# Five more zero products at the start, ScalarE's channel copy ahead of its statistics, batch 2's routing in one piece, and a last tile with its epsilon as a column

## The diff under test

Five things move. TensorE gets five more products of zero rows between the second and third filter block. In the slot of unit 3, ScalarE copies both channel turns before its statistics of the third norm (`squares3`), where one copy came before and one after. In the slot of unit 2, VectorE makes the second half of batch 2's routing directly after the first, where it came after three of the eight row scalings. The last tile is put in the first 128 columns of its bank, and VectorE writes sqrt(128 epsilon) in the column behind; ScalarE squares 129 columns, so that their sum holds epsilon, and GpSimd leaves out its addition for that tile. VectorE, not ScalarE, multiplies that tile by the reciprocal root.

```diff
--- before.py
+++ after.py
@@ -351,6 +351,7 @@
         gate_done, up_done, silu_done, h_done = (sem(n) for n in ("gate_done", "up_done", "silu_done", "h_done"))
         scaled, y_ready, summed = sem("scaled"), sem("y_ready"), sem("summed")
         squared, pool_ve, pool_rs, normed = sem("squared"), sem("pool_ve"), sem("pool_rs"), sem("normed")
+        eps_set, last_normed = sem("eps_set"), sem("last_normed")
         driven, scanned, turned, subbed = sem("driven"), sem("scanned"), sem("turned"), sem("subbed")
         z_ready, z_added = sem("z_ready"), sem("z_added")
         meant3, squared3, pool_ve3, pool_rs3, normed3 = sem("meant3"), sem("squared3"), sem("pool_ve3"), sem("pool_rs3"), sem("normed3")
@@ -634,14 +635,15 @@
                 routed_gate(n)
                 routed_up(n)
 
-            def tile_rows(target, n, t):
+            def tile_rows(target, n, t, place=None):
 
                 l, at = n // GROUPS, slice(t * P, (t + 1) * P)
-                mm(target[:, at], h_shared[n % 2][:, at], w_out[l][:, 0], start=True, stop=False)
+                place = at if place is None else place
+                mm(target[:, place], h_shared[n % 2][:, at], w_out[l][:, 0], start=True, stop=False)
                 for e in range(EXPERTS):
                     if t == 0:
                         pe.wait_ge(scaled, EXPERTS * n + e + 1)
-                    last_ = mm(target[:, at], hs[(EXPERTS * n + e) % 16][:, at], w_out[l][:, 1 + e], start=False,
+                    last_ = mm(target[:, place], hs[(EXPERTS * n + e) % 16][:, at], w_out[l][:, 1 + e], start=False,
                                stop=(e == EXPERTS - 1))
                 return last_
 
@@ -669,8 +671,10 @@
                 pe.wait_ge(normed3, GROUPS)
                 pe.wait_ge(h_done, 2 * LAST + 1)
                 for part in range(PARTS):
+                    if part:
+                        pe.wait_ge(eps_set, 1)
                     for t in range(PART_AT[part], PART_AT[part + 1]):
-                        last_ = tile_rows(last_y[part], LAST, t)
+                        last_ = tile_rows(last_y[part], LAST, t, slice((t - PART_AT[part]) * P, (t - PART_AT[part] + 1) * P))
                     last_.then_inc(y_ready, 1)
 
             def slot(n):
@@ -722,6 +726,7 @@
             pe.wait_ge(fwd_made, 1)
             filter_block(0)
             filter_block(1)
+            keep_running(5)
             pe.wait_ge(fwd_made, 4)
             filter_block(2)
             filter_block(3)
@@ -922,16 +927,20 @@
                 if part == 0:
                     act.wait_ge(pool_ve, LAST - 1)
                 for t in range(PART_AT[part], PART_AT[part + 1]):
-                    last_ = run(tile(LAST, t), last_y[part][:, t * P:(t + 1) * P], ACT.Square, scale=ROOT_P,
-                                accum_out=ssq[LAST % 2][:, t:t + 1])
+                    if part == 0:
+                        target, source = tile(LAST, t), last_y[0][:, t * P:(t + 1) * P]
+                    else:
+                        target, source = drive[0][0][:, 0:P + 1], last_y[1][:, 0:P + 1]
+                    last_ = run(target, source, ACT.Square, scale=ROOT_P, accum_out=ssq[LAST % 2][:, t:t + 1])
                 last_.then_inc(squared, 1)
 
-            def last_normalise(part):
-
-                act.wait_ge(pool_rs, LAST + part + 1)
-                for t in range(PART_AT[part], PART_AT[part + 1]):
-                    last_ = run(tile(LAST, t), last_y[part][:, t * P:(t + 1) * P], ACT.Copy, scale=rs[LAST % 2][:, t:t + 1])
-                last_.then_inc(normed, 1)
+            def last_normalise(tiles_):
+
+                act.wait_ge(pool_rs, LAST + 1)
+                for t in tiles_:
+                    last_ = run(tile(LAST, t), last_y[0][:, t * P:(t + 1) * P], ACT.Copy, scale=rs[LAST % 2][:, t:t + 1])
+                if tiles_[-1] == PART_AT[1] - 1:
+                    last_.then_inc(normed, 1)
 
             def squares3(m):
 
@@ -1023,12 +1032,10 @@
                     normalise1(NEXT_TURN[n + 1][0])
                     silu(n + 2, 0)
                     normalise1(NEXT_TURN[n + 1][1])
-                if n in TURN_SLOT:
-                    copy_channels(1, TURN_SLOT[n][0])
+                for k in TURN_SLOT.get(n, ()):
+                    copy_channels(1, k)
                 if 0 <= n - 3 < GROUPS:
                     squares3(n - 3)
-                if n in TURN_SLOT:
-                    copy_channels(1, TURN_SLOT[n][1])
 
             make_forward(0)
             keep_filter(0)
@@ -1081,11 +1088,10 @@
             table_products(8)
             for n in range(UNITS):
                 slot(n)
-            for part in range(PARTS):
-                last_squares(part)
-            for part in range(PARTS):
-                last_normalise(part)
-            act.wait_ge(normed, LAST + PARTS)
+            last_squares(0)
+            last_squares(1)
+            last_normalise((0, 1, 2))
+            act.wait_ge(last_normed, 1)
             act.dma_start(out_dram[:, BATCH - 1, 1, PART_AT[1]:TILES], home(LAST, PART_AT[1], TILES - PART_AT[1])).then_inc(stored, 16)
 
         @block.gpsimd
@@ -1233,11 +1239,13 @@
 
                 at = slice(PART_AT[part], PART_AT[part + 1])
                 pool.wait_ge(squared, LAST + part + 1)
-                tt(ve[LAST % 2][:, at], ssq[LAST % 2][:, at], eps[:, at], ADD).then_inc(pool_ve, 1)
-                pool.wait_ge(pool_ve, LAST + part + 1)
+                source = ssq[LAST % 2]
                 if part == 0:
+                    source = ve[LAST % 2]
+                    tt(source[:, at], ssq[LAST % 2][:, at], eps[:, at], ADD).then_inc(pool_ve, 1)
+                    pool.wait_ge(pool_ve, LAST + 1)
                     pool.wait_ge(normed, LAST - 1)
-                tt(rs[LAST % 2][:, at], ve[LAST % 2][:, at], half_neg[:, at], ALU.pow).then_inc(pool_rs, 1)
+                tt(rs[LAST % 2][:, at], source[:, at], half_neg[:, at], ALU.pow).then_inc(pool_rs, 1)
 
             def root3(m):
 
@@ -1628,9 +1636,16 @@
             def last_input(part):
 
                 lo, hi = PART_AT[part], PART_AT[part + 1]
-                y = tiles(last_y[part][:])[:, lo:hi]
+                y = tiles(last_y[part][:])[:, lo - PART_AT[part]:hi - PART_AT[part]]
                 dve.wait_ge(y_ready, LAST + part + 1)
                 tt(y, y, home(LAST, lo, hi - lo), ADD).then_inc(summed, 1)
+
+            def last_tile():
+
+                t = PART_AT[1]
+                dve.wait_ge(pool_rs, LAST + PARTS)
+                ts_(home(LAST, t, 1).rearrange("p t c -> p (t c)"), last_y[1][:, 0:P], rs[LAST % 2][:, t:t + 1], None,
+                    MUL).then_inc(last_normed, 1)
 
             def add_tokens(m):
 
@@ -1662,7 +1677,7 @@
                     moments1(ln1_piece(TURN_SLOT[n + 1][0]))
                     hidden(n + 1, 1)
                     route_first(ROUTE_SLOT[n - 1])
-                    between[2] = lambda: route_second(ROUTE_SLOT[n - 1])
+                    route_second(ROUTE_SLOT[n - 1])
                 else:
                     if n - 1 in ROUTE_SLOT:
                         route_first(ROUTE_SLOT[n - 1])
@@ -1716,8 +1731,11 @@
             scale_rows(1, {})
             for n in range(UNITS):
                 slot(n)
+            dve.wait_ge(normed3, GROUPS)
+            nc.vector.memset(last_y[1][:, P:P + 1], float(np.sqrt(P * EPS))).then_inc(eps_set, 1)
             for part in range(PARTS):
                 last_input(part)
+            last_tile()
 
 
 INPUTS = ["L0_attn_x", "L0_attn_t", "L0_ffn_w_shared_in", "L0_ffn_w_shared_out", "L0_ffn_w1_shared", "L0_ffn_w2",
```

## The computation

```python
def reference(...):                       # the 18 inputs
    x = L0_attn_x                         # (4, 1024, 128) f32
    x = _layernorm(x + _L0_attn_ref(x, L0_attn_t), axis=-1)
    x = _layernorm(x + _L0_ffn_ref(x, ...), axis=-1)
    x = _layernorm(x + _L1_attn_ref(x, ...), axis=-1)
    x = _layernorm(x + _L1_ffn_ref(x, ...), axis=-1)
    return x

def _layernorm(x, axis=-1, eps=1e-05):
    m = jnp.mean(x, axis=axis, keepdims=True)
    v = jnp.var(x, axis=axis, keepdims=True)
    return (x - m) / jnp.sqrt(v + eps)

def _L0_attn_ref(x, t):                   # a causal convolution with t (512, 128)
        xf = jnp.fft.rfft(x.astype(jnp.float32), n=L, axis=1)
        tf = jnp.fft.rfft(t.astype(jnp.float32), n=L, axis=0)
        y = jnp.fft.irfft(xf * tf[None], n=L, axis=1)[:, :n, :]
...
def _L1_attn_ref(x, phazor, phazor_init, last_conv_re, last_conv_im):
        # a convolution with the powers of a complex phasor, which the kernel makes as a scan
...
def _L0_ffn_ref(x, w_shared_in, w_shared_out, w1_shared, w2, w_gate, gate_bias):   # L1's is the same
        shared_out = _swiglu(fx @ w_shared_in) @ w_shared_out
        logits = fx @ w_gate + gate_bias
        probs = jax.nn.softmax(logits, axis=-1)
        top_val, top_idx = jax.lax.top_k(probs, K)      # 2 of 8 experts
        wdense = jnp.zeros((S, E), probs.dtype).at[jnp.arange(S)[:, None], top_idx].add(top_val)
        hid = _swiglu(fx @ w1_shared)
        for e in range(E):
            routed_out = routed_out + wdense[:, e:e + 1] * (hid @ w2[e])
```

## Where the time went without the edit

| | before |
|---|---|
| time, median of 3 runs | 284.14 us (284.12 to 285.81) |
| span of the profiled execution | 286.7 us |
| TensorE products busy | 272.1 us (95%) |
| VectorE busy | 220.7 us (77%) |
| ScalarE busy | 175.2 us (61%) |
| GpSimd busy | 159.9 us (56%) |
| first GpSimd step for the last tile (L1236) starts | 283.21 us |
| its second step (L1240) starts | 283.48 us |
| ScalarE's last four passes (L933) | 1.29 us from 283.14 us |
| larger last store issued | 284.05 us |
| smaller last store issued | 284.46 us |

### Its profile

How to read it: one execution, slowest core, us unless ns; L and a number is a source line. 1 busy time by engine, 2 the same in 40 slices (tenths; PEclk the granted TensorE clock), 3 DMA queues, 4 the chain that set the end, 5 groups by cost and what they waited for, 6 DMA issues and landing times.

```text
span 286.7 us, 5279 instructions
## 1 busy us (share of the span) xinstructions
PE 272.1 (95%) x1773; PEld 223.1 (78%) x1773; DVE 220.7 (77%) x471; ACT 175.2 (61%) x618; POOL 159.9 (56%) x239
## 2 busy tenths in 40 slices
PE   8699989989999998969999999999999999999993
PEld 7588878667697786754979697978878696977993
DVE  5895999898997869882799699969888774975701
ACT  2409584967628868662896688578677863540333
POOL 4967943993898765746377758666956110110112
PEclk9899999999999999995999999999999999999999
DMA  6980000002996000940059008500940493097102
GB/s 186 404 238 12 1 0 0 0 2 95 419 421 251 0 0 5 392 195 2 0 202 392 1 7 342 247 0 23 422 185 2 160 402 104 22 410 234 37 2 73
DMA packets 14874, 42.23 MB, mean 147 GB/s; under 512 B 1792, under 2 KB 9600, under 8 KB 10752
## 3 DMA queue, kind: packets, MB, share of 16 engines
q1 hardware_dynamic: 14560, 41.83, 38.7%
q10 hardware_dynamic: 288, 0.07, 0.1%
HBM read 39.53 MB, written 2.36 MB: 146 GB/s over the span
## 4 chain that ended last, share of the span: by engine, by line
PE 69%; DVE 16%; DMA 5%; ACT 5%; issue 2%; POOL 1%; SPq 1%; POOLq 0%; DVEq 0%; ACTq 0%
PE ps L644 33%; PE ps L521 6%; PE ps L617 5%; PE ps L597 5%; PE ps L606 4%; PE ps L640 4%; PE ps L630 4%; DMA first<-gates 3%; PE ps L549 3%; DMA third<-in_fwd 2%; DVE third L1616 2%; DVE second L1434 2%; PE ps L571 1%; PE ps L481 1%; DVE stats L1502 1%
## 5 line engine op out<-in xcount | busy, mean ns | idle before, releaser
L644 PE MATMUL ps<-w_out,third 128*128 128x128 f32 x704 | 89.6, 275 | 0.1
L644 PEld LDWEIGHTS ps<-w_out,third 128*128 128x128 f32 x704 | 83.9, 192 | 0.5 <-DVE third L1616 0.5
L1616 DVE TENSOR_TENSOR third<-ps,first 128x512 f32<-128x512 f32 x88 | 54.2, 682 | 2.9 <-DMA first<-gates 2.6
L876 ACT ACTIVATE first<-ps 128x512 f32<-128x512 f32 x32 | 19.1, 597 | 29.7 <-PE ps L597 16.9
L1226 POOL TENSOR_TENSOR ve<-ssq,eps 128x4 f32<-128x4 f32 x15 | 3.0, 201 | 58.9 <-ACT xy L908 58.8
L644 PE MATMUL ps<-w_out,second 128*128 128x128 f32 x192 | 26.7, 275 | 0.0
L640 PEld LDWEIGHTS ps<-w_out,first 128*128 128x128 f32 x128 | 20.5, 192 | 6.7 <-issue 6.7
L640 PE MATMUL ps<-w_out,first 128*128 128x128 f32 x128 | 24.7, 275 | 0.0
L644 PEld LDWEIGHTS ps<-w_out,second 128*128 128x128 f32 x192 | 24.0, 192 | 0.0
L1604 DVE TENSOR_TENSOR first<-ps,first 128x512 f32<-128x512 f32 x16 | 11.0, 688 | 16.6 <-PE ps L606 15.5
L521 PE MATMUL ps<-second,third 128*128 128x256 f32 x96 | 22.3, 381 | 0.8 <-issue 0.8
(11 more groups left out here) (247 smaller groups left out, 615.7 us busy)
## 6 DMA issues: line engine op xcount, KB each, us to landing
first<-gates SPq DMA_DIRECT2D x32, 1024.0 KB, 8.5
out<-xy SPq DMA_DIRECT2D x7, 256.0 KB, 3.5
xy<-in_L_attn_x SPq DMA_DIRECT2D x2, 512.0 KB, 8.0
w_out<-in_L_ffn_w SPq DMA_DIRECT2D x2, 512.0 KB
third<-in_inv SPq DMA_DIRECT2D x1, 896.0 KB, 8.9
xy<-in_L_attn_x SPq DMA_DIRECT2D x2, 384.0 KB, 8.4
third<-in_fwd SPq DMA_DIRECT2D x2, 256.0 KB, 5.2
third<-in_fwd SPq DMA_DIRECT2D x1, 384.0 KB, 7.5
```

The lines of the kernel that those rows point to most:

```text
L644: last_ = mm(target[:, at], hs[(EXPERTS * n + e) % 16][:, at], w_out[l][:, 1 + e], start=False, stop=(e == EXPERTS - 1))
L876: run(sil[kind], gate_ps[:], ACT.Silu).then_inc(silu_done, 1)
L1616: tt(hs[(EXPERTS * n + e) % 16], rows[:], wbc[n % 2][:, e], MUL).then_inc(scaled, 1)
```

## Measured

Faster: a run takes 1.1% less time than it did.

| | before | after |
|---|---|---|
| time, median | 284.14 us (283.66 to 285.81) | 281.70 us (280.59 to 284.99) |
| ratio | | 0.9887, interval 0.9843 to 0.9930 |
| span of the profiled execution | 286.7 us | 280.0 us |
| that execution's own time | not listed | 281.84 us |

The ratio leaves out the execution of the changed kernel that took 284.99 us, with a mean granted clock of 0.994. The kernel is faster by 1.1%, where 2.3% was forecast, and 281.70 us lies outside the range of 276.3 to 280.0 us. The spans of the two traces differ by 6.7 us, close to the forecast's 6.9 us: the total came out in the traces and not in the times.

What follows compares the result with a forecast made beforehand. TensorE, busy for 95% of the span, was taken as the bound. 284.1 - 1.6 (start) - 5.1 (wait and clock) - 0.2 (tail) = 277.2 us; with 0.3 us allowed for new waits, 277.5 us, range 276.3 to 280.0.

Steps and rivals of the forecast that it cites:

- Which execution the sum starts from: Whole kernel: savings of 1.6, 5.1 and 0.2 us read from the profile were subtracted from 284.1 us.
- The wait of TensorE for the last channel copy: Unit 3's slot: logits wait 2.64 us for ScalarE's copy; moving it removes this, within minus 5.1 us including the clock.
- The clock fall after that wait: After unit 3's logits: 7.8 us to the next unit against 4.3 us at full clock; within the minus 5.1 us.
- The zero products against the fall at the start: TensorE's start: five more zero products fill the 2.59 us gap; wait stays, clock drop goes, minus 1.6 us.
- The routing in one piece: Batch 2's second routing half: 1.7 us earlier on VectorE, but its gates' transpose stands behind another product: 0.
- The tail: Kernel's end: a 0.27 us GpSimd step and the queue behind ScalarE's passes go; larger store may end last: minus 0.2 us.
- The forecast's rival: Zero products at lower clock outlast the gap by 1.5 us, clock falls in another pause: about 285 us; slower 0.02.

## Review

### Why the prediction was wrong in size and right in kind

The main cause: the forecast took two falls of TensorE's clock at full price off a median time that mostly doesn't hold them. The one profiled execution of the kernel before was an unusually long one, with two falls of TensorE's granted clock from 1.00 to 0.50 that most executions don't have together. Its span was 286.7 us; another profiled execution of the unchanged kernel had 281.5 us, with 3.0 us less after the wait for the copy and 2.0 us less at the start. Of 67 executions of the kernel before, sorted by the size of their mean clock, 33 had no fall, 25 only the one at the start, 8 only the one in the middle and one had both. The forecast's 1.6 us and 2.5 us for the falls were taken from the median time, 284.14 us, though half of the executions had neither.

- **Which execution the sum starts from: wrong.** This is the step that failed. 6.9 us were read from a trace of 286.7 us, whose own time was some 288.7 us (an estimate: spans of the kernel before are 2.0 us shorter than their times), and taken from 284.14 us. From 288.7 us, less the 6.7 us by which the traces differ, one comes to 282.0 us; 281.70 us was measured.
- **The wait of TensorE for the last channel copy, 2.6 us: right in the traces, but no constant.** ScalarE made this copy after eight statistics passes. With the copy moved alone, executions without a fall went from 283.57 to 280.96 us, 2.6 us, and the kernel's median to 282.35 us (ratio 0.9914). But the wait was 2.5 and 2.6 us only where the four parts of the gates' load took 9.3 us and more (VectorE scales rows by these gates before the addition that the statistics need); it was 0.8 and 1.0 us where they took 7.5 and 7.8 us, in two kernels that had the zero products and the copy in its old place. In times without a fall, the whole change was worth 1.8 us on a second chip (282.82 to 281.01 us). With everything but the copy's move the kernel took 282.14 us (0.9929), so which part carries how much of the gain isn't settled.
- **The clock fall after that wait, put in at 2.5 us of the 5.1 us: mis-sized.** Where it comes it costs 3.0 to 3.2 us (7.81 us against 4.77 us from the logits to the next unit, and 286.79 us against 283.57 us in the times), but by the mean clocks it came in 9 of 67 executions, 0.4 us on average. A wait of 2.53 us passed without it. The forecast's own numbers, 7.8 us less 4.3 us and 0.7 us, give 2.8 us for it and 5.4 us with the wait, not 5.1 us; that slip is small beside the frequency.
- **The zero products against the fall at the start, 1.6 us: right as the price of one fall, wrong as a mean.** A fall costs 1.66 us in the traces (from the third filter block to the first half's last forward block 15.70 us against 14.04 us; the windows that the forecast summed give 1.7 us), and 1.3 us by the medians on one chip, but it came in 26 of 67 executions, 0.6 us on average. With the products, alone or with other parts, a fall came in 2 of 48 executions. They alone gave 282.52 us (0.9960, 0.9928 to 0.9992), part of which may come from the shorter wait for the copy, 0.8 us in its trace. They filled the pause: the wait behind them is 0 to 1.06 us in five traces, by when the matrices arrive. In one of the five they outlasted it: the block began 0.76 us after ScalarE's last matrix pass did, where 0.34 to 0.35 us is usual, so some 0.4 us late.
- **The routing in one piece, 0: right in the trace.** VectorE's last step for the gates of batch 2 started at 108.15 us in the profile after, 2.2 us before their transpose on TensorE, where it was 0.45 us before it. The transpose started at 110.36 us, 0.86 us after the shared product ahead of it, the same distance as before.
- **The tail, 0.2 us: too much.** From VectorE's last addition to the last store's issue is 1.74 us where it was 2.03 us, but the two stores now follow each other by 0.13 us, not 0.41 us, and the small one lands 2.3 us after its issue, not 1.9 us. The span keeps nothing of it, while the time beyond the span went from 2.0 to 1.8 us. From that addition to the end of the execution's time it is 6.30 to 6.32 us in four traces with the old tail and 6.20 to 6.25 us in three with the new one, so it gained about 0.1 us. Whether routing and tail together carry more isn't settled: with only the copy's move and the zero products the median was 281.19 us, 0.2 us above the whole change beside it, but the mean 0.8 us above it.
- **The forecast's rival,** zero products at the lower clock that outlast the gap by 1.5 us, didn't come: the ten passes took 2.3 us in all five traces with them, at a granted clock of 1.00.

One kernel, with a pause of 2.5 to 2.6 us at the same place, had the fall in one trace and not in another, so a fall in one trace is a chance, to be paid for by its frequency. The Trainium skill, page "TensorE: Matmul & The Clock Gate", section "What's actually happening", says that the monitor behind this clock runs freely and isn't reset when a kernel starts, so that the point of a transition varies from run to run. The two traces agree with that as far as they go; that this is why one fell and the other didn't isn't shown.

The gain can be rebuilt from the frequencies: 2.6 us of wait, 0.4 us and 0.6 us for the falls and 0.1 us for the tail make 3.7 us, an estimate from the runs above. A ratio of 0.9887 is 3.2 us off 284.1 us. The gap left would fit executions in which the wait was nearer 1 us; how often it was isn't known, as only traces show it.

### What to carry to other kernels

Before subtracting from a profile, hold its span against the median time. Here every execution with both numbers had a span 1.7 to 2.1 us below its time, so a span above the times meant that the traced execution was longer than the timed ones, and its extra cost had to be found and left out first. A clock fall after a short pause is to be priced by how often it comes, from the mean clocks of many executions. And a wait behind a transfer is no constant: the same order of work waited 0.8 us or 2.6 us, so one more trace is worth taking before its full length is put into a sum.

### What the runs showed of the hardware that was not expected

- The same kernel, with a 2.5 to 2.6 us pause at the same place, was granted the full clock after it in one trace and half of it in another. By the size of the mean clock, 9 of 67 executions fell in the middle and 26 at the start.
- In the eight traces, the falls came behind waits of TensorE of 2.59, 2.64 and 2.98 us. One of 2.53 us, one of 1.69 us and all shorter ones were followed by none.
- The fall at the start cost 1.65 and 1.66 us in the two traces that have it, the one in the middle 3.04 us in its one trace.
- The clock also falls after TensorE's last product: in the profile after, that product ends at 275.6 us, and the windows from 278 and 279 us have 0.78 and 0.50. No work is left there to be slowed, but it lowers the mean clock by up to 0.004.
- The four 1,024 KB parts of the gates' load took a median of 9.3 to 9.4 us in three traces and 7.5 to 7.8 us in five, and moved about the same bytes in all.
- The last store of 64 KB landed 2.3 us after its issue when issued 0.13 us behind the one of 192 KB, and 1.9 us when issued 0.41 us behind.
